# A fused attention and ternary feed-forward layer: bias split, an x piece and the third weight's loads moved

**Profiler page.** How to read it: one execution, slowest core, us unless ns; L and a number is a source line. 1 busy time by engine, 2 the same in 40 slices (tenths; PEclk the granted TensorE clock), 3 DMA queues, 4 the chain that set the end, 5 groups by cost and what they waited for, 6 DMA issues and landing times.

```text
span 1272.2 us, 17965 instructions; the slowest of 8 cores (1261.5 to 1272.2 us)
## 1 busy us (share of the span) xinstructions
PE 1155.9 (91%) x6502; PEld 453.8 (36%) x6502; DVE 907.3 (71%) x1748; ACT 581.4 (46%) x644; POOL 232.1 (18%) x236
## 2 busy tenths in 40 slices
PE   2898998886698879999999999999899999999997
PEld 0333332232232223333333333333444444444443
DVE  4788879998798786463746545444789777977774
ACT  2898997885354435554655556563011111111110
POOL 4132137764000862010101010000000000000000
PEclk9999998998898989999999999999999999999999
DMA  8999936699879594231423233110623333232303
GB/s 239 309 315 308 314 136 197 206 317 322 243 207 216 170 270 109 65 78 45 103 62 87 71 71 88 37 36 11 160 81 82 93 90 91 65 90 69 75 34 82
DMA packets 129895, 179.54 MB, mean 141 GB/s; under 512 B 90129, under 2 KB 90897, under 8 KB 129810
## 3 DMA queue, kind: packets, MB, share of 16 engines
q1 hardware_dynamic: 120338, 148.67, 41.6%
q0 software_dynamic: 8896, 29.27, 7.4%
q10 hardware_dynamic: 576, 0.46, 0.1%
HBM read 127.41 MB, written 30.93 MB: 124 GB/s over the span
## 4 chain that ended last, share of the span: by engine, by line
PE 66%; DVE 16%; DMA 8%; issue 4%; POOL 3%; ACT 3%; SPq 0%; POOLq 0%; DVEq 0%; ACTq 0%
PE ps L813 31%; PE ps L908 16%; PE ps L564 6%; PE ps L582 6%; DMA stage<-wu 5%; PE ps L589 5%; ACT P L570 2%; POOL G L434 2%; DVE wgq L450 2%; DVE asum L420 2%; DVE wuq L450 1%; DMA stage<-wd 1%; DMA xqT<-XQ 1%; DVE G L434 1%; DVE h L825 1%
## 5 line engine op out<-in xcount | busy, mean ns | idle before, releaser
L570 ACT ACTIVATE P<-ps 128x1024 bf16<-128x1024 f32 x512 | 493.1, 1023 | 260.7 <-PE ps L564 259.2
L813 PE MATMUL ps<-wgq,xqT 128*128 128x512 fp8e4 x1024 | 248.4, 382 | 26.8 <-DMA xqT<-XQ 17.5
L813 PE MATMUL ps<-wuq,xqT 128*128 128x512 fp8e4 x1024 | 251.7, 385 | 13.9 <-DVE h L825 13.9
L819 ACT ACTIVATE T<-ps,tsc 128x512 f32<-128x512 f32 x128 | 88.2, 689 | 385.0 <-PE ps L813 330.3
L908 PE MATMUL ps<-wdq,hqT 128*128 128x512 fp8e4 x1024 | 228.7, 379 | 0.0
L582 PE MATMUL ps<-P,onesb 128*64 128x512 bf16 x1024 | 206.5, 399 | 11.5 <-DVE DT L605 11.4
L589 PE MATMUL ps<-P,V 128*64 128x512 bf16 x1024 | 200.6, 388 | 1.0 <-DVE U L606 1.0
L564 PE MATMUL ps<-Q,K 64*128 64x512 bf16 x1024 | 175.0, 392 | 26.0 <-ACT P L570 13.2
L813 PEld LDWEIGHTS ps<-wgq,xqT 128*128 128x128 bf16 x1024 | 96.0, 98 | 156.7 <-issue 51.5
L813 PEld LDWEIGHTS ps<-wuq,xqT 128*128 128x128 bf16 x1024 | 96.7, 99 | 147.8 <-issue 42.4
L908 PEld LDWEIGHTS ps<-wdq,hqT 128*128 128x128 bf16 x1024 | 97.6, 98 | 126.0 <-issue 12.8
(11 more groups left out here) (95 smaller groups left out, 741.8 us busy)
## 6 DMA issues: line engine op xcount, KB each, us to landing
stage<-wu SPq DMA_DIRECT2D x64, 512.0 KB, 12.1
stage<-wd SPq DMA_DIRECT2D x58, 512.0 KB, 7.2
stage<-wg SPq DMA_DIRECT2D x42, 512.0 KB, 15.7
XB<-x SPq DMA_DIRECT2D x16, 512.0 KB, 4.6
xp_s<-XB SPq DMA_DIRECT2D x16, 512.0 KB, 2.6
Y<-xp_s SPq DMA_DIRECT2D x16, 512.0 KB, 3.9
y<-Y SPq DMA_DIRECT2D x16, 512.0 KB, 2.7
stage<-xT SPq DMA_DIRECT2D x10, 512.0 KB, 13.8
```

Source lines behind the costliest of these rows:

```text
L570: exp_tok[i] = act.do(lambda e: e.activation(P_sb[i % 4][:, :], bank(sb, 2), AF.Exp, bias=-C0, scale=0.125), pv_tok.get(i - 4), t)
L813: tp = pe.do(lambda e, ic=ic, w=w, bk=bk: e.matmul(bank(bk), xqT[b][:, ic, :], W_sb[w][:, 8 * q + ic, sl], start=(ic == 0), stop=(ic == 7) ...
L819: ta = act.do(lambda e: e.activation(T[:, :], bank(gb), AF.Tanh, bias=0.0, scale=tsc[:, t:t + 1]), tp, T_free[k], sc_tok[t])
```

**Old kernel.**

| What | Before |
|---|---|
| Device time, median of 3 runs | 1275.42 us |
| Time of the profiled execution | 1273.93 us |
| Its span on the slowest core | 1272.2 us |
| TensorE matmul busy | 1155.9 us (91%) |
| VectorE busy | 907.3 us (71%) |
| ScalarE busy | 581.4 us (46%) |
| GpSimd busy | 232.1 us (18%) |
| DMA, mean over the span | 141 GB/s |
| Chain that ended last | PE 66%, DVE 16%, DMA 8%, issue 4%, POOL 3%, ACT 3% |

**Reference program.**

```python
x = L0_attn_x                       # (8, 2048, 1024)
x = layernorm(x + attention(x, w_qkv, w_proj, b_proj))
gate = silu(bitlinear(x, w_gate))   # w_gate, w_up: (4096, 1024)
up = bitlinear(x, w_up)
x = layernorm(x + bitlinear(gate * up, w_down))   # w_down: (1024, 4096)
```

**Change tried.** Four things move. The second piece of x is sent on SyncE's queue as the second of twelve, where it had its own place on ScalarE's queue. The split of the projection's bias into three bf16 rows stood before the first q, k, v unit; it is now emitted at step 4 of attention. The attention loop ahead of the first GU runs to step 258. The loads of weight 2 that reuse the transposed x's space were released at step 230; they are now released once the first tile's layernorm, rounding and transposes have been emitted. Two sizes change with it: for weight 2 the clamp follows the multiplication by three blocks and not two, and a clamp of weight 2 is charged 1.2 in the budget that spreads weight work, where it was 0.75.

```diff
@@ -240,7 +240,7 @@
     pieces = ((2, 0), (0, 0), (5, 0), (2, 1), (5, 1), (2, 2), (5, 2), (2, 3), (5, 3), (0, 1), (0, 2), (0, 3))
     t_x4 = {}
     for n, (g, j) in enumerate(pieces):
-        t_x4[(g, j)] = (act if n == 1 else sp).dma(
+        t_x4[(g, j)] = sp.dma(
             sem(f"x0{n}"), stage[n // 2][:, 512 * (n % 2):512 * (n % 2) + 512],
             xT_d[g][:, 512 * j:512 * j + 512])
     for n, (c, co) in enumerate(((8, 1024), (0, 0), (16, 2048))):
@@ -262,20 +262,20 @@
         for c in cs:
             t_w[c] = t
 
-
-    t = dve.do(lambda e: e.memset(b3[:, :], 0.0))
-    tb0 = sp.dma(sem("bias0"), bf[0:1, :], bproj_d[:, :])
-    t = dve.do(lambda e: e.tensor_copy(b3[0:1, :], bf[0:1, :]), t, tb0)
-    t = dve.do(lambda e: e.tensor_tensor(bf[0:1, :], bf[0:1, :], b3[0:1, :], ALU.subtract), t)
-    tm = dve.do(lambda e: e.tensor_copy(bmid[0:1, :], bf[0:1, :]), t)
-    t = dve.do(lambda e: e.tensor_tensor(bf[0:1, :], bf[0:1, :], bmid[0:1, :], ALU.subtract), tm)
-    tl = dve.do(lambda e: e.tensor_copy(blo[0:1, :], bf[0:1, :]), t)
+    t_bias = sp.dma(sem("bias0"), bf[0:1, :], bproj_d[:, :])
 
     def bias_rows():
-        pool.dma(sem("bias1"), b3[1:2, :], bmid[0:1, :], tl)
-        return pool.dma(sem("bias1"), b3[2:3, :], blo[0:1, :])
-
-    t_b3 = bias_rows()
+
+        t = dve.do(lambda e: e.memset(b3[:, :], 0.0))
+        t = dve.do(lambda e: e.tensor_copy(b3[0:1, :], bf[0:1, :]), t, t_bias)
+        t = dve.do(lambda e: e.tensor_tensor(bf[0:1, :], bf[0:1, :], b3[0:1, :], ALU.subtract), t)
+        t = dve.do(lambda e: e.tensor_copy(bmid[0:1, :], bf[0:1, :]), t)
+        t = dve.do(lambda e: e.tensor_tensor(bf[0:1, :], bf[0:1, :], bmid[0:1, :], ALU.subtract), t)
+        t = dve.do(lambda e: e.tensor_copy(blo[0:1, :], bf[0:1, :]), t)
+        pool.dma(sem("bias1"), b3[1:2, :], bmid[0:1, :], t)
+        t_b3[0] = pool.dma(sem("bias1"), b3[2:3, :], blo[0:1, :])
+
+    t_b3 = [None]
     t_wproj = pool.dma(sem("wproj"), wproj_sb[:, :], wproj_d[:, :])
 
 
@@ -438,7 +438,7 @@
             if own:
                 yield 0.8, None
             second.append((w, k, b, t))
-            if len(second) > 2:
+            if len(second) > (3 if w == 2 else 2):
                 yield limit()
         while second:
             yield limit()
@@ -451,7 +451,7 @@
             W_sb[w][:, k, :], G1[b][:, :], -1.0, 1.0, ALU.max, ALU.min, saturate=False),
             t, t_qkv_last[0] if w == 2 else None)
         t_tern[(w, k)] = g1_tok[b]
-        return 0.75, None
+        return 0.75 if w < 2 else 1.2, None
 
     later = []
     now = [0]
@@ -729,7 +729,7 @@
         b = t % 2
         bk = 6 + hf
         pe.do(lambda e: e.matmul(bank(bk), onesb[:, :], b3[:, 512 * hf:512 * hf + 512],
-                                 start=True, stop=False), t_onesb, t_b3, *free[bk], tick=False)
+                                 start=True, stop=False), t_onesb, t_b3[0], *free[bk], tick=False)
         for j in range(4):
             g = 4 * hf + j
             src = AT[b][:, g, :] if g < 7 else AO7[:, 128 * (t % 8):128 * (t % 8) + 128]
@@ -950,27 +950,29 @@
         if credit[0] > 0:
             weight_step(credit)
 
-    for i in range(0, 252, 2):
+    for i in range(0, 258, 2):
         P = i // 32
         if i % 32 == 8 and P + 1 < 8:
             units.extend(qkv_units(P + 1))
+        if i == 4:
+            bias_rows()
         if i == 226:
             load_tile(0)
             load_tile(1)
             load_at(0)
             load_at(1)
-        if i == 230:
-            hold[0] = False
-            for s_ in range(22, 30):
-                stage_tok[s_] = t_qkv_last[0]
-            load_more()
         if i in (242, 244):
             proj_half(0, i // 2 - 121)
             if i == 244:
                 load_at(2)
-        att_weights(None if i < 242 else 0.3)
+        att_weights(None if i < 242 or not hold[0] else 0.3)
         if i > 244:
             bgstep(2.0)
+            if not bg and hold[0]:
+                hold[0] = False
+                for s_ in range(22, 30):
+                    stage_tok[s_] = t_qkv_last[0]
+                load_more()
         if units:
             qkv_unit(*units.popleft())
     assert not units
```

**Predicted.** Gains were expected before TensorE becomes the limit, where VectorE's program order and saturated DMA hold work back. Terms of 8 + 6 + 4 + 3 = 21 us gave 1254 us, range 1236 to 1274.

**Outcome.** New time over old: 0.9892, so faster.

The changed kernel takes 1261.82 us, against 1275.4 us before: a ratio of 0.9892, with a 95% interval of 0.9869 to 0.9914, or 13.6 us less. The profiled execution took 1262.03 us, its span 1260.5 us.

What follows compares the result with a forecast made beforehand.

Steps and rivals of the forecast that it cites:

- no change beyond 2%: Whole kernel: within 2% of the time before, chance 0.57; faster by over 2% 0.37, slower by over 2% 0.06.
- its four terms: Before TensorE becomes the limit: early start 8 us, transposes 6, six attention steps 4, third weight's lag and spacing 3.
- The early start is worth 8 us: At the start: attention begins about 12 us sooner, part comes back through VectorE's bias split and saturated DMA; 8 us kept.
- a case in which the kernel ends slower: Start and first down projection: saturated DMA gives back the whole early start and the third weight comes late; 1285 us.
- Transposes ahead of the loads save 6 us: At the first tile: transposes took 9.03 us, 3.11 in a quiet stretch; with third weight's loads behind them, 6 us go.
- Six steps moved into idle gaps save 4 us: Around the first tile: six attention steps leave the stretch where TensorE is the limit for its idle gaps; 4 us.
- Lag and spacing save 3 us: From 395 to 487 us, third weight's rounding: longer lag and wider spacing recover a few us, later loads cost; 3 us.
- If the third weight comes late, the first down projection waits 20 us longer: First down projection: the late third weight makes it wait some 20 us longer, in the slower case of 1285 us.

**Why the prediction was half right.**

The forecast was 1254 us, 21 us less, in a range of 1236 to 1274, with no change beyond 2% the likeliest case. The time was 1261.8 us, 13.6 us less. The direction and the range held, but the sum did not: three of its four terms, 18 of the 21 us, were worth nothing that the runs can show when each was taken back, and the one taken to be the smallest, 3 us, was worth 10 to 13. That the time fell into the range is in part luck, as the two errors offset each other.

**The main cause** is the charge of 1.2, instead of 0.75, that a clamp of the third weight takes from the budget for weight work. With the charge alone put back the kernel took 1279.37 us where the kernel before took 1278.73 us, a ratio of 0.9996 with an interval of 0.9978 to 1.0014: no gain is left. With the charge and the lag of three (the clamp follows its multiplication by three blocks, not two) alone added to the kernel before, the ratio was 0.9904, against 0.9892 for the whole change: nearly all of the gain is there.

**How it works.** The kernel's schedule adds 0.8 to the budget twice between two evictions of gate or up work, and each clamp takes its charge from it: room for 2.1 clamps at 0.75 and 1.3 at 1.2. Counted in the traces they are 2.3 in the three kernels at 0.75 and 1.4 in the five at 1.2. VectorE executes in program order, so an eviction that TensorE waits for stands behind every clamp put before it, and behind the wait for GpSimd's multiplication that the clamp may need. From the second tile's first gate tanh (ScalarE's tanh of the gate product) to the third tile's last TensorE waited 19.7 to 20.3 us for these evictions at 0.75, and 11.6 to 12.4 us at 1.2, and this stretch took 117.6 to 118.8 us at 0.75 and 104.8 to 106.9 us at 1.2. VectorE's wait for GpSimd ahead of clamps also fell, from 13.5 us to 2.3 us between 395 and 487 us, but it alone does not set the time: over all the clamps it was 11.7 us in the kernel before and 6.9 us with charge and lag put back in the changed one, and the stretch took 118.8 and 117.6 us. How many clamps fall into which tile does not decide either: 17 in the second tile before and 14 after, but 22 with the charge put back, which was no slower than before. From 395 to 487 us TensorE was busy 78.9 of 92 us, against 70.2, and its granted clock rose from 0.89 to 0.96. An estimate from these two clocks: the rise is worth at most 6.4 us of full clock (0.07 of 92 us); what it brought beside the shorter waits was not measured apart. The Trainium skill, in "TensorE: Matmul & The Clock Gate", section "HAM oscillation — how this bites in real kernels", tells of a clock that drops when TensorE is left idle between bursts of matmuls. The rows agree: on the slowest core of each, the three kernels with TensorE busy 70 to 71 us of these 92 had 0.89, and the five with 77.5 to 78.9 us had 0.94 to 0.96.

Point by point:

- *"The early start is worth 8 us": failed.* The first exponential did come 11.3 us sooner, close to the forecast 12 us. The failed step is that only part of it would come back through the busy weight loads: all of it came back: the exponential of step 8 began at 31.9 us in both kernels. The prediction had priced that only as a case in which the kernel ends slower. The first sum of the weights stands early in VectorE's order, its block had not landed, and VectorE waited 12.42 us in front of it with the copy of V behind it: that sum began at 26.51 us, where it had begun at 26.14. The moved bias split then took 5.6 us more of the same engine. With the start put back as it was the ratio was 0.9887 (0.9867 to 0.9906), the same as with the whole change; 8 us would be 0.0063.
- *"Transposes ahead of the loads save 6 us": right at the first tile, nothing in the sum.* The transposes took 3.2 us in place of 9.0, as forecast, and with the loads released at the old place they took 8.4 us and the first tile's first gate tanh came 5.7 us later, counted from the exponential of step 252. But that kernel's ratio was 0.9899, within the intervals the same as 0.9892: by the second tile 0.6 us of the 5.7 were left.
- *"Six steps moved into idle gaps save 4 us": failed.* With the loop back at 252 steps the ratio was 0.9853 (0.9818 to 0.9887), not higher than 0.9892. TensorE's wait for the transposes came back with 10.4 us, yet the first gate tanh came at 328.5 us against 328.1, and by the fourth tile the two kernels stood at the same time (519.3 and 519.4 us).
- *Adding these two terms was itself a step that failed.* Both were priced for the same idle time of TensorE ahead of the first tile. With 252 steps the later release shortened the way from the exponential of step 252 to the second tile's first gate tanh from 76.2 to 68.9 us, and the ratio was 0.9853 where it was 0.9904 without it. With 258 steps, which fill that idle time, it shortened the way from 71.7 to 71.2 us only. So the release may well be worth its 6 us where the steps stay; the intervals just overlap, and the kernel with 0.9904 also had the old start.
- *"Lag and spacing save 3 us": right mechanism, wrong size.* Undoing both left a ratio of 0.9973, so within the whole change they are worth 0.0081, or 10.3 us; alone they are worth 12.6 us. The forecast had the row with 22 of 92 us of idle TensorE in front of it and took a few of them, without asking what each idle piece waited for. The waits of that stretch name VectorE's evictions, for 16.1 us, and the clamps stand in VectorE's order ahead of these.
- *"If the third weight comes late, the first down projection waits 20 us longer": did not happen.* In the kernel with lag and charge alone the last clamp began at 495.7 us, against 484.7 us before, and yet the first down eviction came at 506.8 us instead of 518.4. The 1285 us of that case come out only if the 3 us of lag and spacing go too (1254 + 8 + 3 + 20), which the forecast does not say.

What stays open: the lag on its own. At a charge of 0.75 the lag of three gave 0.9996 and the lag of two 0.9973, with intervals that overlap a little; a lag of two at a charge of 1.2 was not run. So the charge is shown to be needed for the gain, and whether it is enough without the lag is not shown. And the two kernels with 258 and 252 steps differ by 0.0039 with overlapping intervals. In their traces the difference arises after the fourth tile: from 660 to 700 us TensorE was busy 37.5 to 38.0 of 40 us on every core of the five kernels with 258 steps, and 39.8 to 40.0 us on every core of the three with 252. The clock is not the whole reason: on the slowest cores it was 0.96 in three of the five, but 1.00 in the two at a charge of 0.75. Why the attention steps meet the tiles worse there was not followed up.

**What to carry to other kernels.**

When background work shares an in-order engine with evictions that the matmuls wait for, look first at how many background pieces the schedule puts between two evictions, and whether any of them waits there for another engine: here putting one number of that budget back took the whole gain away. Before an early start is priced, find the first instruction in each engine's order that needs data which does not come any earlier; the lead ends there. And two moves that fill the same idle time cannot both be counted: here the added steps left the earlier transposes 0.5 us of the 7.3 us that they brought without them.

**What was not expected of the hardware.**

- The clock took part in both directions. Between 24 and 95 us the changed kernel's granted clock was 0.89, where it had been 1.00. TensorE had begun attention at 11 us and then stood for 9.01 us, up to 28.47 us, until V was copied. On the slowest cores the five kernels with the early start had 0.86 to 0.89 there, the three with the old start 0.98 to 1.00.
- One clamp took between 650 and 1853 ns, with a median of 693 ns, for the same tile. In the timeline of the changed kernel a long one lies over a multiplication on GpSimd:

```profile
444.90 0.68 DVE L821 SCALAR_TENSOR_TENSOR T<-T,ps 128x512 f32<-128x512 f32 x1
445.49 1.85 DVE L450 TENSOR_SCALAR wdq<-G 128x1024 fp8e4<-128x1024 int8 x1
445.67 1.12 POOL L434 TENSOR_SCALAR G<-stage,wst 128x1024 int8<-128x1024 f32 x1
...
449.58 0.68 DVE L450 TENSOR_SCALAR wdq<-G 128x1024 fp8e4<-128x1024 int8 x1
```

  The Trainium skill, in "SBUF — State Buffer", section "SBUF: two separate sides", states that VectorE and GpSimd share one pair of ports, held by one of them for a whole instruction, in VectorE's case for some kinds of instruction only. The two clamps above, 1.85 us with a multiplication beside it and 0.68 us without, fit that in their lengths; but the long one is shown to begin 0.18 us ahead of the multiplication, and no run here isolates it.
